# Storing all of one tile's second column block from GpSimd over fourteen DMA engines, with fewer waits in TensorE's stream

**Trace summary.** How to read it: one execution, slowest core, us unless ns; L and a number is a source line. 1 busy time by engine, 2 the same in 40 slices (tenths; PEclk the granted TensorE clock), 3 DMA queues, 4 the chain that set the end, 5 groups by cost and what they waited for, 6 DMA issues and landing times.

```text
span 205.3 us, 5431 instructions
## 1 busy us (share of the span) xinstructions
PE 176.5 (86%) x2272; PEld 128.2 (62%) x2272; DVE 101.5 (49%) x166; ACT 86.6 (42%) x100; POOL 4.7 (2%) x16
## 2 busy tenths in 40 slices
PE   6887899999999999999999999999989999664000
PEld 6776786677776777767777677776667776310000
DVE  0475775456654566654666546665446665000000
ACT  2332203454533464335543445443453643599000
POOL 5000000000000000000001100000000000000000
PEclk9999999999999999999999999999999999999555
DMA  6999999999999999999999999999999999999993
GB/s 222 420 415 418 443 436 436 400 457 377 420 426 430 433 445 414 425 422 447 420 426 436 427 438 426 422 418 450 437 438 410 427 445 405 443 424 425 432 409 130
DMA packets 6148, 85.06 MB, mean 414 GB/s; under 512 B 760, under 2 KB 760, under 8 KB 1656
## 3 DMA queue, kind: packets, MB, share of 16 engines
q1 hardware_dynamic: 3568, 43.10, 50.0%
q10 hardware_dynamic: 2312, 40.76, 46.5%
q0 software_dynamic: 256, 1.03, 1.2%
HBM read 43.10 MB, written 41.79 MB: 414 GB/s over the span
## 4 chain that ended last, share of the span: by engine, by line
PE 59%; DMA 23%; ACT 5%; SPq 2%; issue 1%; DVE 1%; DVEq 0%; ACTq 0%
PE work_ps L388 30%; DMA x_sb<-in_r_x_dram 23%; PE logit_ps L414 14%; PE work_ps L395 13%; ACT y_sb L257 5%; PE work_ps L403 1%; SPq L157 1%; DVE w_cols L324 0%; DVE turned L313 0%; SPq L169 0%; SPq L168 0%; SPq L166 0%; ACT h_sb L270 0%; DVE w_sb L347 0%; DVE quarters L319 0%
## 5 line engine op out<-in xcount | busy, mean ns | idle before, releaser
L313 DVE COPY turned<-work_ps 128x512 f32<-128x512 f32 x150 | 93.9, 684 | 72.0 <-PE work_ps L388 71.9
L257 ACT ACTIVATE y_sb<-logit_ps 128x1024 f32<-128x1024 f32 x74 | 71.8, 1025 | 63.6 <-PE logit_ps L414 63.6
L388 PEld LDWEIGHTS work_ps<-ident,x_sb 128*128 128x128 f32 x640 | 78.1, 195 | 30.8 <-issue 21.3
L388 PE MATMUL work_ps<-ident,x_sb 128*128 128x128 f32 x640 | 88.9, 288 | 4.8 <-DMA x_sb<-in_r_x_dram 4.0
L414 PE MATMUL logit_ps<-w_cols,h_sb 32*128 32x512 f32 x296 | 42.2, 640 | 2.4 <-ACT y_sb L257 2.4
L395 PE MATMUL work_ps<-turned,w_sb 128*32 128x128 f32 x1280 | 43.2, 276 | 0.0
L395 PEld LDWEIGHTS work_ps<-turned,w_sb 128*32 128x32 f32 x1280 | 32.5, 109 | 5.5 <-issue 0.8
L414 PEld LDWEIGHTS logit_ps<-w_cols,h_sb 32*128 32x128 f32 x296 | 11.6, 182 | 11.1 <-issue 6.7
L270 ACT ACTIVATE h_sb<-work_ps,bias 128x128 f32<-128x128 f32 x8 | 2.9, 368 | 24.2 <-PE work_ps L403 24.2
L242 ACT COPY turned<-work_ps 128x512 f32<-128x512 f32 x10 | 5.9, 587 | 12.9 <-PE work_ps L388 12.9
L403 PEld LDWEIGHTS work_ps<-quarters,same_d 128*128 128x128 f32 x16 | 2.4, 188 | 6.0 <-DVE quarters L319 5.2
(11 more groups left out here) (13 smaller groups left out, 3.4 us busy)
## 6 DMA issues: line engine op xcount, KB each, us to landing
out_dram<-y_sb ACTq DMA_DIRECT2D x8, 3072.0 KB, 21.4
x_sb<-in_r_x_dram SPq DMA_DIRECT2D x6, 3072.0 KB, 25.9
x_sb<-in_r_x_dram SPq DMA_DIRECT2D x7, 2029.0 KB, 26.3
out_dram<-y_sb ACTq DMA_DIRECT2D x7, 2029.0 KB, 20.6
x_sb<-in_r_x_dram SPq DMA_DIRECT2D x5, 1024.0 KB, 10.0
x_sb<-in_r_x_dram SPq DMA_DIRECT2D x1, 2048.0 KB, 21.7
w_sb<-in_L_rec_w_dram SPq DMA_DIRECT2D x2, 512.0 KB, 9.1
out_dram<-y_sb ACTq DMA_DIRECT2D x1, 1024.0 KB, 29.1
```

The lines of the kernel that those rows point to most:

```text
L257: nc.scalar.activation(cols[:, e * per:(e + 1) * per, :], logits[:, e * per * BANK:(e + 1) * per * BANK].rearrange("p (g v) -> p g v", v=B ...
L313: nc.vector.tensor_copy(turned[:, slot, :], bank[:, :]).then_inc(round_copied, 1)
L388: ins = nc.tensor.transpose(bank[:, j * P:(j + 1) * P], blocks[:, m, :], ident[:, :])
```

**Old kernel.**

| | value |
|---|---|
| median of the timed runs | 208.31 us |
| the profiled execution: its own time, and its span | 207.06 us, 205.3 us |
| TensorE, VectorE, ScalarE, GpSimd busy | 86%, 49%, 42%, 2% |
| DMA | 85.06 MB in 6148 packets, mean 414 GB/s over the span |
| DMA queues' share of 16 engines' span: loads, stores by ScalarE, GpSimd | 50.0%, 46.5%, 1.2% |
| waits of TensorE's matmuls for loads of x | 4.0 us in 6 waits |
| mean granted TensorE clock | 0.96 |

**Reference program.**

```python
def reference(r_x, L0_rec_w, L0_rec_b):      # x: 1024 x 10202, w: 10202 x 32, b: 32, all float32
    h = jax.nn.sigmoid(x @ w + b)
    return jax.nn.sigmoid(h @ w.T)           # 1024 x 10202, float32
```

**Patch.** GpSimd's wide transfer of tile 3 now takes the whole second transfer, columns 6144 to 10201, in 126 rows for 14 engines and 2 rows behind them; it waits for the tile's last chunk instead of the one before it. ScalarE's transfer of columns 8154 to 10201 is gone, and the counts of its semaphore are adjusted. TensorE's additions no longer wait for the copy of each of their rounds, and the first round of a tile that took the third bank no longer waits either: the waits of the turns, that come earlier in TensorE's order, cover both. The 16 turns of the identity at the start become a loop of 8 times 2.

```diff
-    WIDE_COLS = slice(MOVES[1] * CHUNK, V - CHUNK)
+    WIDE_COLS = slice(MOVES[1] * CHUNK, V)
     HALF = (WIDE_COLS.stop - WIDE_COLS.start) // 2
...
-            for each in stored:
-                sp.wait_ge(each, 16 * TILES // 2)
+            for i, each in enumerate(stored):
+                sp.wait_ge(each, 16 * (TILES // 2 - (i == WIDE_TILE % 2 * len(MOVES) + 1)))
...
             move_few(AHEAD, 0).then_inc(moved_ahead, 16)
-            pool.wait_ge(probs_ready, EVACS * (CHUNKS * WIDE_TILE + CHUNKS - 1))
+            pool.wait_ge(probs_ready, EVACS * CHUNKS * (WIDE_TILE + 1))
             store_rows(slice(0, WIDE_ROWS)).then_inc(wide_stored, 16)
             move_few(BETWEEN, 8).then_inc(moved_between, 16)
             store_rows(slice(WIDE_ROWS, P)).then_inc(rest_stored, 16)
...
-                        if t == WIDE_TILE and cols.start == WIDE_COLS.start:
-                            cols = slice(WIDE_COLS.stop, cols.stop)
+                        if t == WIDE_TILE and cols == WIDE_COLS:
+                            continue
                         act.wait_ge(probs_ready, EVACS * (CHUNKS * t + c + 1))
                         act.dma_start(y_tiles[t, :, cols], y_sb[:, parity, cols]
                                       ).then_inc(stored[parity * len(MOVES) + k], 16)
...
-                    act.wait_ge(stored[parity * len(MOVES) + MOVES.index(c)], 16 * uses)
-                    if t == WIDE_TILE + 2 and MOVES.index(c) == 1:
+                    wide = t > WIDE_TILE and parity == WIDE_TILE % 2 and MOVES.index(c) == 1
+                    act.wait_ge(stored[parity * len(MOVES) + MOVES.index(c)], 16 * (uses - wide))
+                    if wide:
                         act.wait_ge(wide_stored, 16)
                         act.wait_ge(rest_stored, 16)
...
                     if r >= TURN_BANKS:
                         wait_copied(t, r - TURN_BANKS)
                     elif started and r < 2:
                         wait_copied(t - 1, ROUNDS + r - 2)
-                    elif started:
-                        wait_copied(t - 1, ROUNDS - TURN_BANKS)
...
             def add(t, parity, c):
                 for r in range(c * CHUNK_ROUNDS, (c + 1) * CHUNK_ROUNDS):
-                    wait_copied(t, r)
                     for j in range(ROUND):
...
-            for _ in range(WARM):
-                nc.tensor.transpose(turn_ps[0][:, 0:P], ident[:, :], ident[:, :])
+            with pe.Fori(0, WARM // 2):
+                for _ in range(2):
+                    nc.tensor.transpose(turn_ps[0][:, 0:P], ident[:, :], ident[:, :])
...
             last = (TILES - 1) % 2
+            wait_copied(TILES - 1, ROUNDS - 1)
             add(TILES - 1, last, CHUNKS - 1)
             decode(TILES - 2, 1 - last, CHUNKS - 1, False)
             add_quarters(TILES - 1)
 
-            wait_copied(TILES - 1, ROUNDS - 1)
             pe.wait_ge(h_ready, TILES)
```

**Estimate beforehand.** The prediction took the DMA engines to bound the kernel: sparing two late engines would gain 0.8 to 1.6 us at the end, other parts nothing. It forecast 207.2 us, range 206.2 to 208.8 us, without writing out a sum.

**After the run.** The edit cost 3.6% of the run time.

The changed kernel takes 214.94 us (median of 6 runs, 214.25 to 216.06) where the kernel before takes 207.97 us (median of 6, 206.79 to 209.09): a ratio of 1.036 with a 95% interval of 1.0323 to 1.0397. It is slower. Single executions of the kernel before scatter from 206.8 to 209.6 us, so its median differs from set to set: 208.31 us above, 207.97 here, about 207.2 beside most of the experiments. The span of the profiled execution is 214.1 us against 205.3 us, 8.8 us more; the two profiled executions (215.88 and 207.06 us) lie near opposite ends of their sets, so this is more than the 7.0 us between the medians.

The account below looks back on a forecast made before the run.

Parts of the forecast that it names:

- The DMA engines bound the kernel and are full to the end: Whole run: DMA engines full from the first loads to 200 us, long after TensorE's last work; only an even finish could help.
- TensorE's removed waits and the loop bring nothing: TensorE's removed waits and the loop at the start: no gain by themselves, since the DMA engines bound the kernel.
- GpSimd's longer queue takes some share from loads, but TensorE has slack ahead of the last stores: Loads beside GpSimd's longer queue: they lose some share, but TensorE's slack ahead of the last stores covers it; no size given.
- Sparing the two engines further brings the end forward by 0.8 to 1.6 us: End of run: two spared engines, if late, end at about 201.4 us, the others at 202.2 to 203; likely, not shown.
- The strongest way to the other side is 0.3 to 0.6 us from the rest rows: End of run: if the late engine isn't spared and takes rest rows, the end comes 0.3 to 0.6 us later, about 208.8.
- the balance: Last stretches: how evenly the sixteen DMA engines finish; an even finish at about 201.7 us gives at most 2.1 to 2.3 us.

**Why the prediction was wrong.**

**The main cause.** The change put 2 MB of tile 3's output on GpSimd's queue, as a third queue beside the loads and ScalarE's stores, at a time when the last loads were on their way. Each DMA engine takes one packet of each active queue in turn, and the store had 18 packets for each of fourteen engines in place of 9. It landed 40.2 us after its issue in place of 22.0, the loads' share from 140 to 150 us fell from 63.6% to 36.7%, and the last tile's first load landed 41.1 us after its issue in place of 32.5. TensorE, which had had no slack for this load (it already waited 0.8 us for it before), waited 9.1 us. After the wait its granted clock was lower too (0.72 in the mean of 160 to 170 us, where it had been 1.00; the levels are 2.4 and 1.2 GHz), and its first 16 turns took 3.6 us in place of 2.3. Everything behind it came late, the stores ran out, and the DMA engines lost 6.8 us of work each between 170 and 190 us. From 130 to 170 us they had been full but had moved 0.8 MB less than before, which is 1.9 us at 430 GB/s. The span grew by 8.8 us. Two runs show it: with the same bytes on ScalarE's queue, in place of the third, the load landed after 32.7 us and the kernel took 209.3 us; with GpSimd's store moved two tiles later, out of the way of the loads, the load landed after 31.2 us and the kernel took 208.3 us. The kernel before, timed beside both, took 207.2.

**"The DMA engines bound the kernel and are full to the end": right of the kernel before, taken too far.** Full engines make it tempting to count bytes only, since the bytes do not change (85.06 MB both times). But they are full only because a stock of stores is always waiting, and that stock has a size. In the kernel before, the store issued at 162.5 us landed 17.5 us later, at 180.0, and the next was issued at 175.1: 4.9 us of stock. In the changed kernel that next store was issued at 185.3 us, 10.1 us later. An estimate from these rows, 10.1 - 4.9 = 5.2 us dry, is below the 6.8 measured. One reason is that a landing is that of the last engine: the share of the changed kernel was down to 0.42 from 178 to 179 us and to 0.15 from 180 to 181, though the store ahead (issued at 172.6 us) landed only at 182.0.

**"TensorE's removed waits and the loop bring nothing": right.** With them alone the kernel took 207.17 us against 207.19, and the same span of 205.3 us.

**"GpSimd's longer queue takes some share from loads, but TensorE has slack ahead of the last stores": the step that failed.** It was said without a number, and both numbers were at hand. What failed is the wait that it put at nothing, 9.1 us of TensorE for a load, and with it the price of the third queue. The chain of waits before the change went through this very load (32.5 us of DMA, and TensorE starting right at its end), so there was no slack at the load; what slack there was, 4.9 us, lay behind it. And the landing times had given the price of the third queue: 989.3 KB took 22.0 us on it, about 46 GB/s out of some 430, so that twice the work would take some 44 us (an estimate; 40.2 were measured). Issued at 117 us, it reaches beyond 151 us, where ScalarE needs the block again. It would have shown a second wait: ScalarE stood 13.6 us for it.

How the 8.6 us of the load come about is less exact. GpSimd's own packets, at their mean length, took 18 x 361 ns = 6.5 us of each of the fourteen engines' turns in place of 9 x 305 ns = 2.7 us, which is 3.8 us. The rest is what the loads' turns met: the 8 packets of 8 KB for each engine (309 ns each) that left ScalarE's queue had been cheap ones, and packets of 16 and 24 KB (609 and about 920 ns) took their place. That this counts was measured in another kernel: cutting one of ScalarE's stores into transfers of 8 KB rows, with the same bytes, brought the load 4.2 us forward, to 28.5 us. The split between the two is an estimate.

**Two waits, one cause.** The load's wait and ScalarE's wait ended at 162.2 and 164.5 us, close enough for either to be taken for the cause. With the two rest rows sent by another queue ScalarE went on at 159.0 us, and TensorE at 163.6, and the kernel still took 215.0 us: the load alone suffices here, for nearly the whole loss. With the store cut into more and shorter packets the load came 4.2 us sooner, ScalarE's wait grew to 17.1 us, and the kernel took 221.3 us: ScalarE's wait suffices too, when it is the later. A repair would have to remove both. With GpSimd's store moved from tile 3 to tile 5 TensorE waits for no late load, and of ScalarE's wait 3.5 us are left, for another store.

**"Sparing the two engines further brings the end forward by 0.8 to 1.6 us": not seen, though its late engine exists.** With no engine spared, one engine reported its part of the last store 3.4 us after the fifteenth, and the kernel took 209.3 us. In the kernel before, which takes 72 KB from each of two engines, the last engine was only 0.6 us behind the fifteenth and finished 2.5 us earlier, and the kernel took 207.2 us. At 26.9 GB/s for each engine (430 over sixteen) 72 KB are 2.7 us, so the late engine was most likely a spared one. But by then it stood hardly apart from the others, and they, with more bytes to carry, had to end later. With the larger store placed in tile 5, where it delays no load, the kernel took 208.3 us, a ratio of 1.0029 (0.9991 to 1.0067) to the kernel before: no gain. The last engine reported at 205.5 us in place of 204.7, the fifteenth at 204.8 in place of 204.1, and the average one ended 1.1 us later; the core had moved only 368 GB/s in place of 423 while this store's packets were under way, which is worth 1.3 us. The prediction had the others end at 202.2 to 203 us, because it priced the moved bytes at the usual rate. Which engine is last in either kernel stays open, since the trace does not number the engines.

**"The strongest way to the other side is 0.3 to 0.6 us from the rest rows": wrong in kind.** It looked for the loss at the end of the run, in the balance, where the change was thought to act. The loss began some 50 us earlier, with TensorE's wait up to 162 us.

**What to carry to other kernels.**

A transfer moved to a third queue is not free because its bytes were to be moved anyway: it takes a turn from the loads for each of its packets, as long as the packet, and its own landing goes by its number of packets and by what stands in the other queues. Read the landing time of the transfer that is there, scale it by the packets, and ask two things: which engine waits for the buffer it holds, and which load is in flight meanwhile and is in the chain of waits already. If a store has to be off balance on purpose, place it where no load that the compute engines wait for is under way.

**What the runs showed of the hardware that had not been expected.**

- **Two stores on two queues can slow each other down.** GpSimd's packets of 8040 bytes, described as two pieces of 4020, took 305 ns, as on the other queues (305 to 310 ns). Those of 8116 bytes in one piece took 361 ns in the mean (340 ns in the later store of tile 5), and those of 16232 bytes in one piece 884 ns where the others took 608 to 609 ns. But this is no steady price of the queue. In the changed kernel all 104 of its packets that began between 121 and 134 us took 307 ns; of the 129 between 134 and 152 us, 34 took 0.34 to 1.6 us. In the same 18 us, 21 of ScalarE's 137 packets of 24 KB were slow too, up to 2.5 us in place of 0.91, while the loads' packets of 24 KB kept their 912 ns. With 16232 bytes in one piece, the core moved 314 GB/s from 130 to 140 us in place of 434 with the store on ScalarE's queue. Why it begins at 134 us, and why 4 KB pieces were spared (in the kernel before none of 128 packets was slow), is open.
- **How a row is cut into packets isn't plain from the description.** Two pieces of 4020 bytes went as one packet of 8040, two pieces of 4096 as two packets.
- **One engine of the sixteen falls behind.** With full queues and nothing spared, it reported its part of the last store 3.4 us after the next slowest. In the changed kernel, where the engines had run dry by 182 us and began again together at 186, fifteen engines finished the last store within 0.4 us of each other and one 2.3 us later. Packets of instructions (9 of 16 KB in the whole run, about 1 us each) may be its extra work; no run tested it.
